# Graph attention layer on one core: another order for head 1's W2, head 3's W1, head 2's low parts of P and head 1's source terms

**Profiler page.** The page is one execution under the profiler, slowest core; times in us unless marked ns, Lnnn a source line. Parts: engine busy times, 40 slices in busy tenths (PEclk is TensorE's granted clock), DMA queues, the critical chain, the costliest instruction groups (busy, mean ns, idle before and its releaser), DMA issues.

```text
span 679.2 us, 9383 instructions
## 1 busy us (share of the span) xinstructions
PE 647.4 (95%) x3459; PEld 554.2 (82%) x3468; DVE 485.5 (71%) x885; ACT 335.3 (49%) x572; POOL 244.4 (36%) x152
## 2 busy tenths in 40 slices
PE   6999899899999889999999999999999999999866
PEld 4766468889887778998899889988998899888655
DVE  8899996797959706673687368735874487539886
ACT  7798971447414804444443544363536244424362
POOL 0000000140954450248323842375147613723360
PEclk9999999989999879999999999999999999999969
DMA  8322420134144400122403150216021411600002
GB/s 319 132 71 70 163 71 24 47 94 140 43 144 153 174 23 1 45 72 55 156 25 92 28 183 24 72 46 187 23 68 50 120 39 51 233 24 0 1 1 93
DMA packets 21309, 57.00 MB, mean 84 GB/s; under 512 B 2448, under 2 KB 2704, under 8 KB 21264
## 3 DMA queue, kind: packets, MB, share of 16 engines
q1 hardware_dynamic: 21264, 56.40, 26.0%
HBM read 51.67 MB, written 4.72 MB: 83 GB/s over the span
## 4 chain that ended last, share of the span: by engine, by line
PE 60%; DVE 3%; ACT 1%; POOL 1%; issue 1%; ACTq 0%; DVEq 0%
PE O L1088 21%; PE R L994 6%; PE R L1000 6%; PE R L997 6%; PE R L1060 5%; PE R L1063 5%; PE R L1066 5%; PE R L1016 1%; PE O L1182 1%; PE R L1042 1%; PE O L1185 1%; PE O L1188 1%; POOL Pl L920 1%; DVE junk L631 1%; DVE junk L832 0%
## 5 line engine op out<-in xcount | busy, mean ns | idle before, releaser
L916 POOL TENSOR_TENSOR W2l<-Wr,W2h 128x768 fp32r<-128x768 f32 x48 | 97.5, 2035 | 215.0 <-ACT W2h L378 215.0
L994 PE MATMUL R<-W1h,xTh 128*128 128x384 f32 x312 | 105.8, 339 | 0.0
L920 POOL TENSOR_TENSOR Pl<-L,Ph 128x512 fp32r<-128x512 f32 (+1 forms) x34 | 47.9, 1428 | 159.5 <-ACT Ph L427 159.2
L1000 PE MATMUL R<-W1h,xTl 128*128 128x384 f32 x312 | 104.9, 336 | 0.0
L997 PE MATMUL R<-W1l,xTh 128*128 128x384 f32 x312 | 104.8, 336 | 0.0
L631 DVE CUSTOM_DVE_ANT_0 junk<-h,abc 128x768 bf16<-128x768 f32 x64 | 65.2, 1019 | 33.9 <-ACT h L390 32.4
L1088 PE MATMUL O<-W2h,gh 128*128 128x512 f32 (+1 forms) x384 | 79.5, 343 | 3.0 <-ACT W2h L378 3.0
L1088 PE MATMUL O<-W2l,gh 128*128 128x512 f32 (+1 forms) x384 | 77.7, 338 | 0.4 <-POOL W2l L916 0.4
L1088 PE MATMUL O<-W2h,gl 128*128 128x512 f32 (+1 forms) x384 | 77.1, 336 | 0.0
L1060 PE MATMUL R<-Ph,hh 128*128 128x512 f32 x176 | 71.6, 407 | 0.0
L1063 PE MATMUL R<-Pl,hh 128*128 128x512 f32 x176 | 70.3, 400 | 0.0
(11 more groups left out here) (167 smaller groups left out, 1197.3 us busy)
## 6 DMA issues: line engine op xcount, KB each, us to landing
Wr<-in_W SPq DMA_DIRECT2D x95, 384.0 KB, 3.2
abc<-in_as SPq DMA_DIRECT2D x8, 384.0 KB, 4.4
abc<-in_ad SPq DMA_DIRECT2D x8, 384.0 KB, 5.7
h_rows<-h SPq DMA_DIRECT2D x8, 384.0 KB, 2.3
hl<-h_rows SPq DMA_DIRECT2D x8, 384.0 KB, 4.3
xin<-in_xT SPq DMA_DIRECT2D x6, 256.0 KB, 5.4
xr<-in_x SPq DMA_DIRECT2D x1, 1536.0 KB, 8.3
out<-res SPq DMA_DIRECT2D x4, 384.0 KB, 2.3
```

Of the source, the lines that this page charges most:

```text
L916: e.tensor_tensor(W2l[:, m % N2, :], Wr[:, n, :], W2h[:, m % N2, :].bitcast(f32), ALU.subtract).then_inc(s_w2l, 1)
L920: e.tensor_tensor(Pl[:, t, d0:d1], L[:, t, d0:d1], Ph[:, t, d0:d1].bitcast(f32), ALU.subtract).then_inc(s_Pl, 1)
L994: e.matmul(bank[:, 0:HALF], xTh[:, f, xs], hi[:, ws], start=f == 0, stop=False)
L1000: m = e.matmul(bank[:, 0:HALF], xTl[:, f, xs], hi[:, ws], start=False, stop=f == FT - 1)
```

**Old kernel.**

| | before |
|---|---|
| time, median of 3 runs | 680.41 us (678.62 to 680.86) |
| the profiled execution's own time | 680.98 us |
| its span | 679.2 us |
| TensorE busy | 647.4 us, 95% |
| VectorE busy | 485.5 us, 71% |
| ScalarE busy | 335.3 us, 49% |
| GpSimd busy | 244.4 us, 36% |
| granted TensorE clock, 245 to 250 and 250 to 255 us | 0.76 and 0.56 |
| granted TensorE clock, 255 to 295 us | 1.00 |

**Computes.**

```python
def gat_layer(x, W, a_s, a_d, b, edge_index, concat):
    h = (x @ W).reshape(n, H, C)
    alpha_s = jnp.einsum('nhc,hc->nh', h, a_s)
    alpha_d = jnp.einsum('nhc,hc->nh', h, a_d)
    e = jax.nn.leaky_relu(alpha_s[src] + alpha_d[dst], NEG_SLOPE)
    m = jax.ops.segment_max(e, dst, num_segments=n)
    e = jnp.exp(e - m[dst])
    denom = jax.ops.segment_sum(e, dst, num_segments=n)
    alpha = e / (denom[dst] + EPS)
    out = jax.ops.segment_sum(h[src] * alpha[:, :, None], dst, num_segments=n)
    return out.reshape(n, H * C) + b
h = jax.nn.elu(gat_layer(x, W1, a_src1, a_dst1, b1, edge_list, concat=True))   # 8 heads of 768
y = gat_layer(h, W2, a_src2, a_dst2, b2, edge_list, concat=True)               # 1 head of 768
out = _layernorm(x + y)
```

**Modification.** Three orders are changed; what is computed stays. Head 1's rows 0 to 3 of W2 are loaded and split ahead of head 3's W1. GpSimd writes head 2's low parts of P and their sums ahead of the last rows (5) of head 1's W2 and the last three tiles of head 3's W1. TensorE broadcasts head 1's source terms after the first chunk of A of head 0, not ahead of the denominators of head 0, and VectorE takes the reciprocals of head 0 ahead of two pairs of score sums.

```diff
-    LOADS += [("w1", 3, k) for k in range(FT)] + [("w2", 1, k) for k in range(FT)]
+    LOADS += [("w2", 1, k) for k in range(N2)] + [("w1", 3, k) for k in range(3)]
+    LOADS += [("w2", 1, k) for k in range(N2, FT)] + [("w1", 3, k) for k in range(3, FT)]
...
 sync_program: the loads in the order of LOADS, the reload of head 2 behind ("w1", 3, 3)
...
 scalar_program, h == 1
                     for k in range(3):
-                        high_w1(3, k)
+                        high_w2(1, k)
 scalar_program, h == 2
                     for t in range(NT):
                         high_h(2, t)
-                    high_w2(1, 2)
-                    high_w2(1, 3)
                     high_w2(1, 4)
                     scaled_as(2, 24)
                     scores(2, 2, 0, NT, ring_bank("r2", 2, 0), (gl_value(1, FT - 1), (s_g, 2 * FT)), 8)
                     high_w2(1, 5)
+                    for k in range(3, FT):
+                        high_w1(3, k)
 scalar_program, between the chunks of head 1
-                    if h == 1 and c < 5:
-                        if c < 3:
-                            high_w1(3, c + 3)
-                        else:
-                            high_w2(1, c - 3)
+                    if h == 1 and c == 0:
+                        high_w2(1, 3)
+                    if h == 1 and 2 <= c < 5:
+                        high_w1(3, c - 2)
...
 vector_program
             low_P(0, 3, 0, N)
+            reciprocals(0)
             e.wait_ge(s_h32, 16)
             sums_h(1, 3, h32[:, 1, :], abc[:, 1, :, :])
             wait_abc(2)
...
-                reciprocals(h)
-                if h == 0:
+                if h:
+                    reciprocals(h)
+                else:
                     maxima(1, 0, NT, ring_bank("as", 1, 0))
...
 gpsimd_program, h == 2
                     low_w2(0, 4)
                     low_w2(0, 5)
-                    for k in range(FT):
+                    for k in range(N2):
+                        low_w2(1, k)
+                    for k in range(3):
                         low_w1(3, k)
-                    for k in range(FT):
-                        low_w2(1, k)
+                    low_w2(1, 4)
...
                 for t in range(NT):
                     low_P(h, t, 0, N)
                 sums_P(h - 1, 0, N, lambda t, h=h: Pl_value(h, t))
+                if h == 2:
+                    low_w2(1, 5)
+                    for k in range(3, FT):
+                        low_w1(3, k)
...
 tensor_program
-            sources(1, 16)
             denominators(0)
             for c in range(FT):
+                if c == 1:
+                    sources(1, 16)
```

More of the change, by code:

```diff
@@ L288, in sync_program @@
             load_raw("w2", 0, 5)
-            load_raw("w1", 3, 0)
-            load_raw("w1", 3, 1)
+            load_raw("w2", 1, 0)
+            load_raw("w2", 1, 1)
             store_h(2, 1)
-            load_raw("w1", 3, 2)
+            load_raw("w2", 1, 2)
             reload_h(1)
@@ L295, in sync_program @@
             store_h(2, 3)
-            for k in range(3, FT):
+            load_raw("w2", 1, 3)
+            load_raw("w1", 3, 0)
+            load_abc(3)
+            for k in range(1, 3):
                 load_raw("w1", 3, k)
-            load_abc(3)
-            for k in range(4):
+            for k in range(N2, FT):
                 load_raw("w2", 1, k)
+            load_raw("w1", 3, 3)
             reload_h(2)
             for k in range(4, FT):
-                load_raw("w2", 1, k)
+                load_raw("w1", 3, k)
             for h in range(EARLY, H):
```

**Outcome.** The edit hardly moved the run time (-0.45%).

| | before | after |
|---|---|---|
| time, median of 14 runs each, side by side | 680.61 us | 678.05 us |
| ratio after to before, 95% interval | | 0.9955 (0.9942 to 0.9968) |
| span of the profiled execution | 679.2 us | 676.0 us |

The kernel became faster by 0.45%, about 3 us (the medians lie 2.6 us apart). The head of the page of the kernel after shows where TensorE stands; its busy time fell by 1.9 us and the span by 3.2.

A forecast was written before the change was run, and what follows sets the result against it. The prediction took TensorE to bound the kernel. It counted 2.5 us from the order around head 1's C and 1 us from the source terms, together 3.5 us, giving 677.0 us, range 673.0 to 680.5 us.

The forecast's parts named there:

- what the forecast named first: Head 1's C to head 2's A: W2 rows 0 to 3 split early, first five C chunks without a gap; 2.5 us.
- The new wait: Last C chunk of head 1: waits some 5 us for row 5's low part, done near 243 us behind the sums.
- the 2.8 to 5.6 that were named: Remaining two thirds of head 1's last C chunk: 2.8 us at full clock, twice that at half.
- The forecast's strongest way to a slower kernel: Waits for row 5 and before head 0's C each halve the clock 6 us, costing 3 us twice; about 683 us.
- The source terms: Head 1's source terms, moved into head 0's A: their 2.6 us wait comes back only in part, 1 us.
- The bound: VectorE almost full from 130 to 160 us; TensorE soon waits for its divisions, so only 1 us comes back.
- The gain around C: From head 1's C to head 2's A: the new order there saves 2.5 us.
- its two terms: Head 2's A starts near 249 us, not 250, and avoids a slow stretch worth about 2 us.
- ScalarE's fewer high parts: Ahead of head 2's scores: one high part of W2 in place of three, 1.5 us less of 2.30.

**Why the prediction was right in the time, and which steps of it were not.**

The forecast was 677.0 us, 3.4 less than before, mainly from the order around head 1's C. Measured were 678.05 us beside 680.61, a ratio of 0.9955 (0.9942 to 0.9968).

**The main cause** is what the forecast named first: head 1's rows of W2 split earlier, and in part the earlier low parts of P and their sums. Between ScalarE's copy of head 1's reciprocals and the first matmul of head 3's B the kernel took 70.81 us before and 66.53 after. Of these 4.28 us, 1.36 are an earlier start of head 2's denominators (48.33 us behind the copy, not 49.69), and 2.92 the stretch from there on (18.20 us, not 21.12), which before was run in part at a granted clock of 0.56 (250 to 255 us). With the source terms' move taken back, the kernel still had a ratio of 0.9934 (0.9908 to 0.9961). The same stretch took 66.66 to 67.26 us in the profiles of three further kernels with W2's rows split early (row 5's low part behind the sums or ahead of the low parts of P), and 70.46 us in that of the kernel before with the source terms moved.

**The two orders do not add up.** GpSimd's order alone, on the kernel before (row 5's low part behind the low parts of P and the sums, all else as it was), gave 0.9961 (0.9939 to 0.9983). The earlier W2 rows alone (row 5's low part ahead of the low parts of P, the source terms in their old place) gave 0.9935 (0.9909 to 0.9961), no less than both together without the source terms' move. In one profile each they gained in different places. With the earlier rows alone the denominators started 46.26 us behind the copy, not 49.69, but the stretch from there on stayed slow, 21.00 us. With GpSimd's order alone the denominators started no earlier (49.77 us), but the stretch took 18.14 us at full clock. With the earlier rows in place, GpSimd's order only chooses whether TensorE waits 5.0 us for the sums or 4.6 us for row 5.

**The new wait was seen rightly.** The forecast had the low part of row 5 near 243 us and a wait of some 5 us; it came at 242.40 with a wait of 4.58. The 16 matmuls behind it took 5.49 us, the upper end of the 2.8 to 5.6 that were named, since TensorE restarted at a low clock (0.61 from 240 to 245 us and 0.71 from 245 to 250). That this wait is what now sets the pace was shown by moving row 5's low part between the low parts of P and the sums: 673.11 us, ratio 0.9885 (0.9860 to 0.9909), and a stretch of 61.39 us. The forecast's strongest way to a slower kernel, a slow clock of 6 us and more behind each of two new waits, came about in part: the matmuls ran slowly for 5.5 us behind this one and for 3.4 us behind the one told below. The waits and slow stretches of before were gone in exchange.

The Trainium skill, page "TensorE: Matmul & The Clock Gate", section "What's actually happening", says that the array's clock is halved after the engine has stood idle and comes back once it has been busy. The windows after agree (0.61 and 0.71 around the stop, 1.00 from 250 us on); but a stop of 3.3 us in the kernel with GpSimd's order alone left the clock at 1.00.

**The source terms: the step that failed.** The forecast counted 1 us back of the 2.6 us wait for head 1's source terms. There was none: moved alone, on the kernel before, they gave a ratio of 0.9994 (0.9975 to 1.0013), and after the change head 1's reciprocals were copied 1.00 us later than before. The bound was named, but the 1 us was not worked out from it: VectorE is full there. It had 0.3 us of waits for another engine left between 130 and 165 us, against 0.7 before, and its last division of head 0's A began only 0.14 us earlier (after, then before):

```profile
157.48 0.68 DVE L714 TENSOR_TENSOR y<-R,rb 128x512 f32<-128x512 f32 x1
157.62 0.68 DVE L711 TENSOR_TENSOR y<-R,rb 128x512 f32<-128x512 f32 x1
```

TensorE ran ahead of it, then stopped 3.5 us ahead of a tile of B of head 2, whose bank was not yet divided out, and did the next matmuls slowly (timeline of TensorE after; idle time in brackets, then windows):

```profile
155.71 0.69 PE L1004 MATMUL R<-W1h,xTh 128*128 128x384 f32 x1 [3.46 <-DVE L L714]
```

```profile
150.00:155.00 5.00, 2.25 (x10) 1.49 (x8) 4.84 (x7) 1.33 (x2) 1.48 (x1) 1.00 0.92 275
155.00:160.00 5.00, 4.29 (x16) 4.29 (x17) 4.76 (x10) 2.65 (x4) 0.00 (x0) 0.66 0.75 276
```

ScalarE's copy of the next tile of B waited for TensorE 2.00 us in place of 0.85, and head 1's scores started at 165.78 us, not 164.78. Whether this is a steady cost of 1 us is open: the times show none, and one profile without the move, that of GpSimd's order alone, was later still (200.67 us, beside 199.41).

**The gain around C was put too low:** 2.5 us, against 4.28 from the copy to head 3's B. The forecast compared clock times, and there its two terms held: head 2's A started 1.2 us earlier, near its 249 us (248.63, at full clock, not 249.80), and was 2.1 us shorter. It had written 1 and about 2 us, which add up to 3, and took 2.5. But A started there although head 1 was 1 us late, not early. Counted from the copy, head 2's P was done 2.41 us earlier (35.67 us, not 38.08), where the forecast counted 1.5, for ScalarE's fewer high parts. The part that it left out lay mainly on VectorE, in head 1's elu, where one weight tile fewer was split beside it (told at the end): the last high part of that elu came 22.98 us behind the copy, not 24.12. What this alone is worth in the time was not measured.

So the time came out near in part by luck. In the two profiles the source terms lost 1.00 us where 1 was counted as gained, and 1.8 us more than counted was gained behind them; these two misses went against each other.

**What to carry to other kernels.**

When two products of a slow engine are needed by one fast engine, ask in which order the fast one uses them and how much of its own work lies between: here 1.8 us of work put ahead of 3.9 us, not behind, let 3.0 us of matmuls run meanwhile, and took the ratio from 0.9955 to 0.9885. Before counting a removed wait as gained, look at the engine that the work behind it needs: here that engine was full, a wait of 2.6 us came back as one of 3.5 us at the next tile, and the time did not change (0.9994). Measure parts of a change alone: two that each give 0.4 to 0.7% may give no more together.

**What the runs showed of the hardware.**

In head 1's elu, VectorE's instructions that read SBUF alone took two to five times as long when they began while a GpSimd instruction ran: 0.98 and 2.08 us in place of 0.42, and 2.2 in place of 0.75. Before (timelines of VectorE and GpSimd; the last row is the same instruction, begun while GpSimd rested):

```profile
206.46 1.95 POOL L910 TENSOR_TENSOR W1l<-Wr,W1h 128x768 fp32r<-128x768 f32 x1 [2.54 <-ACT W1h L367]
206.62 2.08 DVE L717 TENSOR_SCALAR L<-L 128x512 f32<-128x512 f32 x1
...
210.78 0.42 DVE L717 TENSOR_SCALAR L<-L 128x512 f32<-128x512 f32 x1
```

The change leaves this step without a weight tile: 0.42 us instead of 2.08, and the step from the first to the second chunk's high part took 2.84 us (206.03 to 208.87) and not 4.49 (205.03 to 209.52). The division, which reads one operand from PSUM, kept its 0.68 to 0.69 us in both kernels, also beside GpSimd (at 202.62 us before and 203.62 after).

The Trainium skill, page "SBUF — State Buffer", section "Who interferes with whom", says that a VectorE instruction with two SBUF inputs contends with a GpSimd instruction that reads SBUF; that one in a two-port mode, which tensor_scalar can enter, and one of GpSimd block each other for a whole instruction, the first to issue going first; and that one with at most one SBUF input outside those modes does not contend. These rows agree: 2.08 against 0.42 us, and 0.68 to 0.69 throughout.

The times of one kernel also followed the granted clock of the whole run: of nine runs without the source terms' move, the three at a clock of 0.986 took 675.0 to 675.1 us, the two at 0.979 took 679.4 and 679.9. That is more than the change is worth, so one run of each kernel would not have settled it.
